# Bitonic sort of graph edges: three quarters of each stage's maxima made on GpSimd as a wrapping sum less the minimum

**Profiler page.** One profiled execution on the slowest core, in us unless ns is written; L12 is line 12 of the kernel. 1 busy time (PEld: TensorE's weight loads), 2 busy tenths in 40 slices (PEclk: granted clock), 3 DMA queues, 4 the chain that ended last, 5 costly groups with the idle time before them and its releaser, 6 DMA issues.

```text
span 13089.0 us, 119836 instructions
## 1 busy us (share of the span) xinstructions
PE 6430.8 (49%) x32675; PEld 5856.3 (45%) x32675; DVE 8009.7 (61%) x16727; ACT 1078.8 (8%) x767; POOL 7452.1 (57%) x7770
## 2 busy tenths in 40 slices
PE   3000110155555555555555455655565655553677
PEld 2000110155555555555554455555555555553233
DVE  8999999955555555555554655555555555555343
ACT  1222333200000000000000000000000000002223
POOL 1000000277777777777776677777777777774432
PEclk9997555577777777777776677777777777776778
DMA  0000000122222222222225322222222222227887
GB/s 17 0 0 0 0 0 0 35 53 54 53 54 53 54 53 53 53 54 54 53 53 52 99 58 58 58 58 58 58 59 58 58 58 58 54 53 90 152 182 203
DMA packets 541927, 744.11 MB, mean 57 GB/s; under 512 B 265521, under 2 KB 378802, under 8 KB 540850
## 3 DMA queue, kind: packets, MB, share of 16 engines
q0 software_dynamic: 248320, 509.06, 19.7%
q1 hardware_dynamic: 293554, 234.46, 5.5%
HBM read 545.14 MB, written 197.79 MB: 57 GB/s over the span
## 4 chain that ended last, share of the span: by engine, by line
POOL 51%; issue 22%; DVE 17%; DMA 5%; PE 3%; another core or an unknown queue 1%; POOLq 0%; ACT 0%; SPq 0%; DVEq 0%; ACTq 0%
POOL work L489 51%; DMA out_scores<-side 4%; DVE table L961 3%; DVE table L962 3%; DVE table L938 3%; DVE table L937 3%; PE banks L643 2%; PE banks L528 1%; PE banks L552 1%; DVE table L977 1%; DMA edges<-sorted_edges 1%; DVE patterns L1175 0%; DVE side L1177 0%; DVE table L976 0%
## 5 line engine op out<-in xcount | busy, mean ns | idle before, releaser
L581 PE MATMUL banks<-work 128*128 128x128 f32 x29440 | 5453.1, 370 | 4153.3 <-DMA work<-h_table,edges 2024.6
L581 PEld LDWEIGHTS banks<-work 128*128 128x128 f32 x29440 | 5278.3, 282 | 4328.1 <-DMA work<-h_table,edges 2112.2
L1050 DVE TENSOR_TENSOR table<-table,banks 128x256 f32 x7360 | 3020.3, 410 | 4335.3 <-PE banks L581 4325.8
L489 POOL DMA_INDIRECT work<-in_emb,edges x3680 | 3507.9, 953 | 3604.5 <-DMA edges<-sorted_edges 2454.5
L489 POOL DMA_INDIRECT work<-h_table,edges x3680 | 3515.3, 955 | 1236.8 <-issue 1139.4
L1030 DVE TENSOR_SCALAR work<-patterns,edges 128x256 f32<-128x256 f32 x7360 | 3017.4, 410 | 0.1
L552 PE MATMUL banks<-ident,table 128*128 128x128 f32 x416 | 76.0, 368 | 1998.2 <-DVE table L939 1971.2
L552 PEld LDWEIGHTS banks<-ident,table 128*128 128x128 f32 x416 | 73.0, 199 | 2001.4 <-DVE table L939 1974.2
L511 POOL DMA_INDIRECT work<-g_table,group_items x400 | 396.1, 990 | 631.3 <-PE banks L625 411.8
L707 ACT COPY table<-table 128x4096 f32<-128x4096 f32 x170 | 612.9, 3605 | 1580.1 <-DVE table L962 1305.3
L962 DVE COPY_PREDICATED table<-table 128x2048 f32<-128x2048 int32 x155 | 452.6, 2920 | 0.0
(11 more groups left out here) (157 smaller groups left out, 1836.6 us busy)
## 6 DMA issues: line engine op xcount, KB each, us to landing
out_scores<-side SPq DMA_DIRECT2D x288, 512.0 KB, 2.7
work<-in_emb,edges POOLq DMA_INDIRECT x3680, 2.5
work<-h_table,edges POOLq DMA_INDIRECT x3680, 2.5
h_table<-table SPq DMA_DIRECT2D x1, 18816.0 KB, 67.9
side<-in_emb SPq DMA_DIRECT2D x98, 192.0 KB
g_table<-table SPq DMA_DIRECT2D x1, 18816.0 KB, 67.8
edges<-sorted_edges SPq DMA_DIRECT2D x920, 12.0 KB
work<-g_table,group_items POOLq DMA_INDIRECT x400, 11.4
```

What stands on the lines that cost most here:

```text
L489: pool.indirect_dma_start(rows[:, q * QUARTER + t, :], None, source, bass.IndirectOffsetOnAxis(edges[q][:, t * RECORD:t * RECORD + 1], 0), ...
L581: last = pe.matmul(product_ps(q, t)[:, h * DIM:(h + 1) * DIM], places[:, (q % 2) * QUARTER + t, h * P:(h + 1) * P], rows[:, q * QUARTER + ...
L1050: dve.tensor_tensor(into, into, product_ps(q, t), ALU.add).then_inc(folds[y] if t < QUARTER - 1 else folded[y][q], 1)
```

**Starting point.**

| what | value |
|---|---|
| median of 3 runs | 13089.82 us (13084.92 to 13095.91) |
| the profiled execution, its own time | 13090.81 us |
| its span | 13089.0 us |
| VectorE busy | 8009.7 us (61%) |
| GpSimd busy | 7452.1 us (57%) |
| TensorE busy | 6430.8 us (49%) |
| ScalarE busy | 1078.8 us (8%) |

**Computes.**

```python
def _global_item_conv(emb, rows, cols, vals, layers):
    n = emb.shape[0]
    h = emb
    acc = emb
    for _ in range(layers):
        h = jax.ops.segment_sum(vals[:, None] * h[cols], rows, num_segments=n)
        acc = acc + h
    return acc / (layers + 1)
...
g = _global_item_conv(item_emb, rows, cols, adj_values, LAYERS)
hidden = g[items]
seq_hidden = jnp.take_along_axis(hidden, alias_inputs[:, :, None], axis=1)
...
select = W_K * _normalize(sess_emb)
scores = select @ _normalize(g).T
```

**Modification.** In the 162 stages with a shared direction, VectorE still makes the mask and all minima, but only a quarter of the maxima (512 pairs of 2048). For the other 1536 pairs GpSimd adds the two keys as integers, which wraps, into `key_sum`, and then subtracts the minimum. The addition may start as soon as the stage's keys are there; the subtraction waits for VectorE's minimum. The next stage's comparison on VectorE, the turns on TensorE and the reader of the sorted keys wait for GpSimd's share too. The 21 stages with two directions are as before.

```diff
--- before.py
+++ after.py
@@ -44,6 +44,7 @@
 BIN_SHIFT = 24
 LAST_KEY = float(2 ** 23)
 EDGE_PIECES = 5
+POOL_PAIRS = 1536
 
 
 HIGHS = (BINS - 1) // 16 + 1
@@ -104,6 +105,30 @@
     return 0 if k <= COLUMN_BITS else 2 * (k - COLUMN_BITS) - 1 + (k < PHASES and j < COLUMN_BITS)
 
 
+def column_bit(j):
+
+    return j - COLUMN_BITS if j >= COLUMN_BITS else j
+
+
+def shares_highs(k, j):
+
+    return k <= COLUMN_BITS or j < COLUMN_BITS or k == PHASES
+
+
+def shares_before(k, j):
+
+    return sum(shares_highs(p, q) for p in range(1, k + 1) for q in range(p - 1, -1, -1) if p < k or q > j)
+
+
+def share_of(view, bit, whose):
+
+    at = POOL_PAIRS
+    if 2 ** bit <= at // 2:
+        return view[:, 0:at // 2 ** bit, :] if whose == "pool" else view[:, at // 2 ** bit:, :]
+    h = 2 ** bit * at // (SORT_COLS // 2)
+    return view[:, :, 0:h] if whose == "pool" else view[:, :, h:]
+
+
 def partners(keys, j, mirrored):
 
     halves = keys.rearrange("p (b two h) -> p b two h", two=2, h=2 ** j)
@@ -177,6 +202,7 @@
         dst_ok, key_high = (in_table(at + k * COLS, EDGE_COLS, I32) for k in range(2))
         records = in_table(at, TILES * RECORD)
         assert at + TILES * RECORD <= TABLE_WORDS
+        key_sum = in_table(at + TILES * RECORD, POOL_PAIRS, I32)
         at += 2 * COLS
         halves = in_table(at, COLS, BF16)
         high, low = halves[:, 0:COLS], halves[:, COLS:2 * COLS]
@@ -293,6 +319,10 @@
         edges_split = sem("edges_split")
         sort_step = sem("sort_step")
         compared = sem("compared")
+        keys_made = sem("keys_made")
+        lows_made = sem("lows_made")
+        key_sums = sem("key_sums")
+        highs_made = sem("highs_made")
         swapped = sem("swapped")
         vals_copied = sem("vals_copied")
         keys_turned = sem("keys_turned")
@@ -472,6 +502,31 @@
             pool.tensor_scalar(src, src, 0.0, float(N_NODES - 1), ALU.max, ALU.min).then_inc(edges_masked, 1)
 
 
+            def highs(k, j):
+
+                s, x, shares = stage_of(k, j), turns_before(k, j), shares_before(k, j)
+                kin, kout, bit = keys[(s + x) % 2].bitcast(I32), keys[(s + x + 1) % 2].bitcast(I32), column_bit(j)
+                if s:
+                    pool.wait_ge(compared, s)
+                    wait_past(pool, highs_made, shares)
+                if x:
+                    pool.wait_ge(keys_placed_act, x * (TURN_BANKS // 2))
+                    pool.wait_ge(keys_placed_dve, x * (TURN_BANKS // 2))
+                mirrored = k <= COLUMN_BITS and j == k - 1
+                a, b = (share_of(y, bit, "pool") for y in partners(kin, bit, mirrored))
+                low, high = (share_of(y, bit, "pool") for y in partners(kout, bit, mirrored))
+                both = key_sum.rearrange("p (b h) -> p b h", b=a.shape[1])
+                pool.tensor_tensor(both, a, b, ALU.add).then_inc(key_sums, 1)
+                pool.wait_ge(key_sums, shares + 1)
+                pool.wait_ge(lows_made, shares + 1)
+                pool.tensor_tensor(high, both, low, ALU.subtract).then_inc(highs_made, 1)
+
+            pool.wait_ge(keys_made, 1)
+            for k in range(1, PHASES + 1):
+                for j in range(k - 1, -1 if k < PHASES else BLOCK_BITS - 1, -1):
+                    if shares_highs(k, j):
+                        highs(k, j)
+
             def gather_rows(y, source):
                 @each_turn(pool, TURNS)
                 def _(i):
@@ -541,9 +596,10 @@
 
 
 
-            def turn(x, k, last_stage, stage_after_turn):
+            def turn(x, k, last_stage, highs_after, stage_after_turn):
 
                 pe.wait_ge(compared, last_stage + 1)
+                pe.wait_ge(highs_made, highs_after)
                 if x:
                     pe.wait_ge(swapped, stage_after_turn + 1)
                 source = keys[(last_stage + x + 1) % 2]
@@ -564,9 +620,9 @@
 
             for k in range(COLUMN_BITS + 1, PHASES + 1):
                 x = 2 * (k - COLUMN_BITS - 1)
-                turn(x, k, stage_of(k - 1, 0), stage_of(k - 1, COLUMN_BITS - 1))
+                turn(x, k, stage_of(k - 1, 0), shares_before(k, k - 1), stage_of(k - 1, COLUMN_BITS - 1))
                 if k < PHASES:
-                    turn(x + 1, k, stage_of(k, COLUMN_BITS), stage_of(k, k - 1))
+                    turn(x + 1, k, stage_of(k, COLUMN_BITS), shares_before(k, COLUMN_BITS - 1), stage_of(k, k - 1))
 
             def layer(y):
                 @each_turn(pe, TURNS)
@@ -927,7 +983,8 @@
             done(dve.tensor_copy(missing, missing_i))
             done(dve.tensor_scalar(filled.bitcast(I32), missing, part_f[:, 0:1], None, ALU.is_gt))
             done(dve.copy_predicated(keys[0][:, EDGE_COLS:EDGE_COLS + BINS], filled.bitcast(I32), bin_key))
-            done(dve.tensor_scalar(keys[0], keys[0], way[:, 0:1], None, ALU.mult))
+            dve.tensor_scalar(keys[0], keys[0], way[:, 0:1], None, ALU.mult).then_inc(keys_made, 1)
+            dve.wait_ge(keys_made, 1)
 
 
             compares = [0]
@@ -947,6 +1004,7 @@
                 vin = turned_ps if from_turn else vals[s % 2]
                 if s:
                     dve.wait_ge(compared, s)
+                    wait_past(dve, highs_made, shares_before(k, j))
                     wait_past(dve, swapped, s - 1)
                 if k <= COLUMN_BITS or j < COLUMN_BITS or k == PHASES:
                     bit = j if k <= COLUMN_BITS or (j < COLUMN_BITS and k < PHASES) else (
@@ -954,7 +1012,11 @@
                     mirrored = k <= COLUMN_BITS and j == k - 1
                     (a, b), (c, d) = partners(kin, bit, mirrored), partners(kout, bit, mirrored)
                     m = swap[s % 2].rearrange("p (b h) -> p b h", h=2 ** bit)
-                    compare(a, b, c, d, (m, True)).then_inc(compared, 1)
+                    dve.tensor_tensor(m, a, b, ALU.is_gt).then_inc(sort_step, 1)
+                    compares[0] += 1
+                    dve.tensor_tensor(c, a, b, ALU.min).then_inc(lows_made, 1)
+                    dve.tensor_tensor(share_of(d, bit, "dve"), share_of(a, bit, "dve"), share_of(b, bit, "dve"), ALU.max
+                                      ).then_inc(compared, 1)
                     dve.wait_ge(vals_copied, s + 1)
                     dve.wait_ge(sort_step, compares[0])
                     (a, b), (c, d) = partners(vin, bit, mirrored), partners(vout, bit, mirrored)
@@ -1007,6 +1069,7 @@
 
 
             dve.wait_ge(compared, STAGES)
+            dve.wait_ge(highs_made, shares_before(PHASES, BLOCK_BITS - 1))
             by_tile = records.bitcast(I32).rearrange("p (t w) -> p t w", w=RECORD)
             sorted_keys = sorted_of(keys[SORTED_KEYS].bitcast(I32))
             dve.tensor_scalar(near_i.rearrange("p (c m) -> p c m", m=TURN_BLOCKS), sorted_keys, 16, BIN_NODES - 1,
```

**After the run.** Run time went up by 5.6%.

| | before | after |
|---|---|---|
| median of 3 runs | 13089.82 us | 13829.9 us (13821.78 to 13831.94) |
| ratio | 1 | 1.0565, 95% interval 1.0546 to 1.0584 |
| span of the profiled execution | 13089.0 us | 13828.1 us |
| VectorE busy | 8009.7 us | 8695.7 us |
| GpSimd busy | 7452.1 us | 9028.0 us |

The kernel is 740 us slower. The sort alone holds 731.9 us of it (the last row); behind it little differs.

The account below looks back on a forecast made before the run. The prediction took VectorE for the sort's bound, with GpSimd's work excluding it: 6.7 us more less 1.5 us over 162 stages, 845 us, gives 13935 us. It forecast 13940 us, range 13150 to 14250.

Parts of the forecast that it names:

- the bound of the sort: VectorE in the sort: no idle time before its operations, so whatever leaves it is saved and whatever holds it is paid.
- the smaller maximum: VectorE's maximum in 162 stages, 512 pairs instead of 2048: gives back 1.51 us a stage, 245 us in all.
- The line through the times for 1024 and 2048 pairs: VectorE's maximum: from 1.27 us for 1024 pairs and 2.28 us for 2048, 512 pairs take 0.77 us.
- a GpSimd operation on 1536 pairs: GpSimd's addition and subtraction in each stage: 2.19 ns an element, 3.36 us each, 6.7 us a stage.
- what the old trace showed for operations with one input: VectorE mostly stood still while GpSimd worked (31.22 us against 2.08); expected likewise for the sort's two-input operations, so nothing overlaps.
- 5.2 us for all 162 stages: Each sort stage becomes a sum, 6.7 us more less 1.5 us: 845 us in all, giving 13935 us.
- handing over between the engines: Passing work between VectorE and GpSimd in the sort: adds some tens of microseconds.
- short inner runs on GpSimd: GpSimd's operations on short inner runs in the sort: may add more time, no size given.
- The strongest counter-case: In the sort, both GpSimd operations hide behind the copies, 245 us stay saved: 12845 us; faster had 0.18.

**Why the prediction was right, and where its sum was too large.**

The forecast was 13940 us, slower; measured are 13829.9 us. The main cause is the one it named: while GpSimd reads SBUF, VectorE's operations with two SBUF inputs stand still, and the other way round, so that a stage of the sort becomes the sum of both engines' work, 16.05 us instead of 11.21. SBUF is the on-chip memory in which the keys, the masks and the values lie. This was shown, not only argued. With VectorE making every maximum itself, and GpSimd's operations working on unrelated tiles with nobody in the sort waiting for them, the kernel took 14066.67 us (one run) against 13089.54. With GpSimd's operations replaced by ones that only write, all the waits kept and every maximum on VectorE, it took 13109.76. With the copies' data in PSUM, TensorE's output memory, in 77 of the 162 stages, it took 13525.28 instead of 13829.9. And with 512 pairs on GpSimd instead of 1536 it took 13332.76, a third of the loss.

- The prediction took VectorE for the bound of the sort. Right: the sort ended 731.9 us later, and the growth of VectorE's own records, with 41 us of idle time, makes up 732 us.
- It expected the smaller maximum to give back 1.51 us in each stage. It gave 1.60 us (2.28 less 0.68), 259 us in all. The line through the times for 1024 and 2048 pairs came out a little too high for 512.
- It took a GpSimd operation on 1536 pairs for 3.36 us, from an addition of 3516 elements in 7.70 us. In an ordinary stage of the changed kernel it was about 3.27 us, reckoned from one record's end to the next. Then 2 x 3.27 - 1.60 = 4.94 us, and the stage grew by 4.84.
- It carried over to the sort's two-input operations what the old trace showed for operations with one input: ten of them took 31.22 us beside GpSimd and 2.08 us alone. No row of the old trace showed it for two inputs. It was right for the sort's operations whose two inputs both lie in SBUF, predicated copies included. The Trainium skill, "SBUF — State Buffer", section "Who interferes with whom", says it as a rule, and adds that a GpSimd instruction which only writes doesn't contend with them, nor does a VectorE instruction with at most one SBUF input outside its two-port modes. The traces agree with both: the kernel took 20 us more with 10.4 us of iotas in every stage, and copies took 2.3 to 2.5 us beside GpSimd once their data came from PSUM.
- It reckoned 5.2 us for all 162 stages, 845 us, and added that handing over between the engines costs some tens of microseconds and that short inner runs on GpSimd may cost more. This is where it was too large. The sort lost 732 us, 4.52 us a stage in the mean, and the ordinary stage shows no cost of handing over. Short inner runs went the other way. Where the addition works on runs of one or two keys it took 2.4 to 2.6 us behind a copy instead of 3.28; one such stage takes 19.78 us, 15.65 in the kernel before.

Where the 113 us between 845 and 732 lie can be read from the lengths of all stages, from comparison to comparison, in the two traces:

| stages | growth in the traces | at 845 / 162 us each | less by |
|---|---|---|---|
| 86 ordinary ones | 415.8 us (4.83 each) | 448.6 us | 32.8 us |
| 35 with an addition on runs of one or two keys beside the copies | 145.2 us (4.15 each) | 182.6 us | 37.4 us |
| 21: seven with values from PSUM, the one before and the one behind each | 72.3 us | 109.5 us | 37.2 us |
| 18: six in which an addition stood long (17.3 to 17.4 us), the one before and the one behind each | 90.4 us (5.02 each) | 93.9 us | 3.5 us |
| the first and the last | 8.3 us | 10.4 us | 2.1 us |

In the first row sizes were off: GpSimd's two operations (3.27 us instead of 3.36), what the maximum gave back (1.60 instead of 1.51), and the two copies, which took 2 x 2.26 us behind GpSimd's operations and 4.63 us together in the kernel before. In the third the subtraction is hidden behind the copies from PSUM (that stage takes 13.03 us, the ordinary one 16.05). In the fourth VectorE ran on through its next operations while an addition of GpSimd waited, and then stood idle for up to 6.8 us before a comparison; that won nothing against the ordinary stage.

The strongest counter-case, that VectorE's operations at one element a cycle leave GpSimd its access, would have given 12845 us. It fails at the SBUF inputs, not at the rate: the copies from PSUM run at the same rate (2.34 us for 2048) and do leave it.

**What to carry to other kernels.**

Where VectorE's operations have two inputs in SBUF, work handed to a GpSimd instruction that reads SBUF is added to their time and not hidden, and here GpSimd needed 6.5 us for what VectorE does in 1.6; with one input of VectorE's predicated copies in PSUM the work beside them was hidden. Before such a move look for a stretch in the old trace where both work, and compare VectorE's records in it with the same operation alone. Measure from one record's end to the next, since a record counts the time in which its instruction is shut out.

**What the hardware showed beyond that.**

- The alternation isn't fair. In the run in which GpSimd read unrelated tiles and nobody waited for it, one of its additions stood for 685.25 us behind VectorE's stream of two-input operations, though the same two streams had alternated instruction by instruction before. In the changed kernel such a run-on happened six times, in the first stage of each of the phases 7 to 12, and ended after 17.4 us, because there VectorE's next comparison must wait for GpSimd; the addition with 685.25 us began in that same stage of phase 7. What tips the engines from one pattern into the other is open; no run was made for it.
- In the same run one GpSimd subtraction stands with 14.67 us beside six VectorE operations on 1024 pairs, in the first stage with two directions. VectorE wasn't slowed by it: its six operations start about 1.9 us apart there and in the same stage of the kernel before, where GpSimd has no work in the sort. The subtraction ended 3.3 us after the last of the six, so it too was shut out until VectorE turned to copies with data from PSUM. Those took 4.7 to 5.0 us with GpSimd's operations of 3.4 us beside them, as they did without them (4.8 to 5.0).
- The iota of 6112 words took 5.22 us, 0.85 ns a word, where 256 words had taken 0.34 us and 128 had taken 0.28, a slope of 0.47 ns a word; an estimate of 3 us from that slope was too low.
- VectorE's records grow when GpSimd writes beside it, and its pace hardly changes: comparisons, minima and maxima are 2.84 us long instead of 2.28 and still 2.20 us apart.
